# Moving the second batch's norm, keys and values into the first attention of a transformer block

## What was changed

- Batch 1's first norm is written to a buffer of its own (the space `S`, free after the weights are split), its transposes, keys and values go to the banks of the gate and up products instead of the score banks, and all of it stands between the steps of batch 0's attention. Its first two score units follow the first gate; the other ten stand at step 2 of the first body.
- The attention output is computed with tokens on the partitions, by `E` as the stationary operand, so it is no longer copied out and transposed.
- The second norm's split halves `Y2` have a place per batch parity; the copy of the second half (`move_second_half`) goes.
- ScalarE's copy of the up weights stands ahead of the exponentials. The down weights are centred in two parts on VectorE, and GpSimd makes their upper as well as their lower parts.
- Of 35 dummy products, 17 remain.
- The expert weights of both halves of batch 0 are transposed ahead of the first body. In the other bodies the last part of the previous batch's output moves ahead of the product of step 20, and the next batch's first norm is cut in quarters.

```diff
+SCORES_AT, SCORES_FIRST = 6, 2
+        Y2_h, Y2_l = sb("Y2_h", [P, 2, T], F32R), sb("Y2_l", [P, 2, T], F32R)
+        def first_norm(b):
+            return S[:, :, :].rearrange("p n (t d) -> p (n t) d", d=P) if b == 1 else Y
+        def front_bank(b, h, what):
+            return (UB if what == "keys" else GB)[h] if b == 1 else SC[h]
+        def gate_bank(b, h):
+            return [DB, GB[2]][h] if b == 0 else SC[1 - h]
...
# GpSimd, after the splits of the gate and up weights
+            pow_ln1(1, 0)
+            pow_ln1(1, 1)
             pow_attention(0, 0)
-            pool.wait_ge(wd_upper, 1)
-            lower_down(0, NC // 2)
+            key_products(1, 0)
+            key_products(1, 1)
             pow_ln2(0, 0)
             pow_attention(0, 1)
-            lower_down(NC // 2, NC - 1)
-            lower_down(NC - 1, NC, LASTC).then_inc(wd_split, 1)
+            pool.wait_ge(down_centred, 1)
+            split_down(0, DOWN_CUT)
             pow_ln2(0, 1)
-            pow_ln1(1, 0)
-            pow_ln1(1, 1)
-            key_products(1, 0)
-            key_products(1, 1)
+            pool.wait_ge(down_centred, 2)
+            split_down(DOWN_CUT, NC - 1)
+            split_down(NC - 1, NC, LASTC).then_inc(wd_split, 1)
...
# TensorE, the attention output
-                for j in range(j0, j1):
-                    u = UNITS.index((h, j))
-                    c0 = UNIT_COL[u]
-                    last = nc.tensor.matmul(SC[1 - h][:, c0:HALF], VP[:, u, :],
-                                            E[:, UNIT_AT[u]:UNIT_AT[u] + HALF - c0], start=j == 0, stop=j == end - 1)
+                for t in range(TPH):
+                    js = range(TPH * h + t + 1)
+                    for j in js:
+                        u = UNITS.index((h, j))
+                        at = UNIT_AT[u] + t * P - UNIT_COL[u]
+                        last = nc.tensor.matmul(SC[1 - h][:, t * P:(t + 1) * P], E[:, at:at + P], VP[:, u, :],
+                                                start=j == 0, stop=j == js[-1])
...
# TensorE, after the scores of batch 0
             max_row(0)
+            pe.wait_ge(wgu_split, 1)
             fill(2)
             max_all(0)
             fill(5)
-            attend(0, 0, 0, TPH)
             sum_all(0)
-            attend(0, 1, 0, 2)
-            oT(0, 0)
-            attend(0, 1, 2, NT)
-            oT(0, 1)
-            fill(14)
+            attend(0, 0)
+            attend(0, 1)
+            yT(1, 0)
+            yT(1, 1)
+            fill(6)
             y2T(0, 0)
-            fill(14)
+            keys(1, 0)
+            values(1, 0)
+            keys(1, 1)
+            values(1, 1)
             pe.wait_ge(wgu_split, 2)
             projections(0, 0)
             y2T(0, 1)
+            fill(4)
             gate(0, alone=True)
             projections(0, 1)
-            yT(1, 0)
-            projections(0, 2)
+            scores(1, 0)
+            scores(1, 1)
+            weightsT(0, 0, alone=True)
+            weightsT(0, 1, alone=True)
             body(1, True)
...
# VectorE, after the sums of batch 0
+            ln1_variance(1, 0)
+            ln1_variance(1, 1)
             epsilon(0)
-            centre_down()
+            centre_down(0)
             x1(0, 0)
-            ln1_variance(1, 0)
+            centre_down(1)
             x1(0, 1)
-            ln1_variance(1, 1)
+            yT(1, 0)
+            yT(1, 1)
             y2T(0, 0)
+            values(1, 0)
+            keys(1, 0)
+            values(1, 1)
+            key_terms(1)
             y2T(0, 1)
+            keys(1, 1)
             logits(0)
             dve.wait_ge(ramp_ready, 1)
             pick_experts(0)
+            expert_weights(0)
+            weightsT(0, 0)
+            weightsT(0, 1)
+            shift(1, 0)
+            shift(1, 1)
             product(0, 0)
-            expert_weights(0)
-            yT(1, 0)
             product(0, 1)
             body(1, True)
```

More of the change, by code:

```diff
@@ L46 @@
 NSH = NC - NR
+DOWN_CUT = 6
 def rows(c):
@@ L167, in sandwich, with second_norm_columns, key_scratch @@
         Wg_s, Wu_s = work[:, 0:FF], work[:, FF:2 * FF]
+        def first_norm(b):
+            return S[:, :, :].rearrange("p n (t d) -> p (n t) d", d=P) if b == 1 else Y
+        def second_norm_columns(b):
+            return TU[:, :, :].rearrange("p n t -> p (n t)") if b == 0 else YF[:, :]
+        def key_scratch(b):
+            flat = H[:, 2:4, :].rearrange("p n t -> p (n t)") if b == 1 else OT[:, :]
+            return flat.rearrange("p (t d) -> p t d", d=P)
         H_h, H_l = sb("H_h", [P, RING, HALF], F32R), sb("H_l", [P, RING, HALF], F32R)
@@ L315, in _ @@
             sp.dma_start(Wd_s[0:LASTC, NC - 1, :], swd[full * P:SHARED, :]).then_inc(wd_loaded, 16)
-            for b in range(1, NB):
-                sp.wait_ge(x_loaded, 16 * b)
+            for b in range(2, NB):
+                sp.wait_ge(x_loaded, 16 * (b - 1))
                 sp.dma_start(X[:, b, :, :], xt[b]).then_inc(x_loaded, 16)
@@ L422, in _, with split_down @@
             lower_gate_up(Wu_l, Wu_s, Wu_h).then_inc(wgu_split, 1)
-            def lower_down(c0, c1, r=P):
-                for c in range(c0, c1, 2):
-                    w = slice(c, min(c + 2, c1))
+            def split_down(c0, c1, r=P):
+                pairs = [slice(c, min(c + 2, c1)) for c in range(c0, c1, 2)]
+                for w in pairs:
+                    last = nc.gpsimd.tensor_copy(Wd_h[0:r, w, :], Wd_s[0:r, w, :])
+                step(last)
+                for w in pairs:
                     last = nc.gpsimd.tensor_tensor(Wd_l[0:r, w, :], Wd_s[0:r, w, :], Wd_h[0:r, w, :].bitcast(F32),
@@ L459, in body @@
             def body(b, first, last=False):
-                f = b - 1
+                f, at = b - 1, SCORES_FIRST if first else SCORES_AT
                 for k in range(STEPS):
@@ L467, in body @@
                         lower(f - 1, STEPS + k - LAG_H, False)
-                    if k == (8 if last else 20) and not first:
+                    if k == (8 if last else 19) and not first:
                         ffn_pow(f - 1, 1)
@@ L521, in transposes, with yT @@
                 return last
-            def yT(b, h, alone=False):
-                if h == 0 and not alone:
+            def yT(b, h):
+                if h == 0 and b > 1:
                     pe.wait_ge(lg_ready, b)
-                if h == 1 and not alone:
+                if h == 1 and b > 1:
                     pe.wait_ge(wT_ready, NH * (b - 1) + 1)
                 pe.wait_ge(y_ready, NH * b + h + 1)
-                transposes(SC[h], lambda t: Y[:, h * TPH + t, :]).then_inc(yT_ps, 1)
+                transposes(front_bank(b, h, "y"), lambda t: first_norm(b)[:, h * TPH + t, :]).then_inc(yT_ps, 1)
             def keys(b, h):
@@ L533, in keys @@
                 pe.wait_ge(ylo, NH * b + h + 1)
-                split3(SC[h][:, :], A_h[:, :], A_l[:, :], YT_h[:, c], YT_l[:, c]).then_inc(kk_ps, 1)
+                split3(front_bank(b, h, "keys")[:, :], A_h[:, :], A_l[:, :], YT_h[:, c], YT_l[:, c]).then_inc(kk_ps, 1)
             def values(b, h, alone=False):
-                bank = [GB[2], DB][h] if alone else SC[h]
-                pe.wait_ge(klo, NH * b + h + 1)
+                bank = [GB[2], DB][h] if alone else front_bank(b, h, "values")
+                pe.wait_ge(ylo if b == 1 else klo, NH * b + h + 1)
                 if alone:
@@ L551, in scores @@
                     pe.wait_ge(klo, u + 1)
+                elif u == 0 and b == 1:
+                    pe.wait_ge(lg_ready, b)
+                    pe.wait_ge(klo, NH * (b + 1))
+                elif u == 1 and b == 1:
+                    pe.wait_ge(y2lo, NH * b)
                 elif u == 0:
@@ L636, in gate_projection @@
                 tok = slice(g * HALF, (g + 1) * HALF)
[L637 to L640, removed]
+                if c == 0:
+                    pe.wait_ge(y2lo, NH * f + g + 1)
+                if s < 2:
+                    pe.wait_ge(v_ev, NH * 1 + s + 1)
+                if s == 2:
+                    pe.wait_ge(wT_ready, 2)
                 if s >= 3 and routed(s - 3):
@@ L689, in body @@
             def body(b, first, last=False):
-                f = b - 1
+                f, at = b - 1, SCORES_FIRST if first else SCORES_AT
                 for k in range(STEPS):
-                    if last or k not in (SCORES_AT + 1, SCORES_AT + 2):
-                        if last or k != SCORES_AT + 3 and (not first or k >= 5):
+                    if last or k not in (at + 1, at + 2):
+                        if last or k != at + 3 and (not first or k >= 2):
                             projections(f, k)
[L697 to L703, removed]
+                        if k >= LAG_D and (last or k not in (at + 3, at + 4)):
                             down(f, k - LAG_D, first)
@@ L706, in body @@
                             down(f - 1, STEPS + k - LAG_D, False)
-                    if k == 5:
+                    if k == 5 and not first:
```

(152 more changed lines are left out.)

112 lines of the change are left out of this document (47 added, 65 removed).

## What the kernel has to compute

```python
x = x + layernorm(attn(layernorm(x)))      # x: (4, 1024, 128)
x = x + layernorm(ffn(layernorm(x)))

def attn(x):
    q, k, v = x @ Wq + bq, x @ Wk + bk, x @ Wv + bv
    s = where(causal, q @ k.T / sqrt(128), -1e30)
    e = exp(s - max(s, axis=(-2, -1)))
    return (e / sum(e, axis=(-2, -1))) @ v

def ffn(x):                                # 8 experts, INTER = 176
    scores = softmax(x @ gate_w.T)
    topw, topi = top_k(scores, 2)
    w = scatter(topi, topw / sum(topw))
    y = sum_e w[:, e] * ((silu(x @ wg[e]) * (x @ wu[e])) @ wd[e])
    return y + (silu(x @ swg) * (x @ swu)) @ swd
```

## Where the time went without the edit

| | |
|---|---|
| median of 3 runs | 416.97 us (416.64 to 417.49) |
| the profiled execution's time | 417.06 us |
| its span | 415.3 us |
| TensorE products busy | 371.1 us (89%) |
| VectorE busy | 265.7 us (64%) |
| ScalarE busy | 267.1 us (64%) |
| GpSimd busy | 215.3 us (52%) |
| mean granted TensorE clock | 0.979 |

### Profiler output for the unedited kernel

One profiled execution on the slowest core, in us unless ns is written; L12 is line 12 of the kernel. 1 busy time (PEld: TensorE's weight loads), 2 busy tenths in 40 slices (PEclk: granted clock), 3 DMA queues, 4 the chain that ended last, 5 costly groups with the idle time before them and its releaser, 6 DMA issues.

```text
span 415.3 us, 5554 instructions
## 1 busy us (share of the span) xinstructions
PE 371.1 (89%) x1658; PEld 280.1 (67%) x1658; DVE 265.7 (64%) x592; ACT 267.1 (64%) x669; POOL 215.3 (52%) x239
## 2 busy tenths in 40 slices
PE   3889768998999989998997799998899899999992
PEld 2565545775577868765675688775587787887881
DVE  5567644955459894955559585856456685674761
ACT  4553767656597966655796866656598756655552
POOL 3906733610478675411577665420386475576762
PEclk9999998899999999999999989999999899999998
DMA  7710002930130004630220002830120004662000
GB/s 217 220 52 2 1 0 65 217 101 27 52 101 2 0 26 143 162 106 9 68 78 2 25 27 67 212 104 26 51 103 0 25 27 130 184 206 68 11 15 25
DMA packets 27181, 30.72 MB, mean 74 GB/s; under 512 B 3048, under 2 KB 15824, under 8 KB 27152
## 3 DMA queue, kind: packets, MB, share of 16 engines
q1 hardware_dynamic: 26576, 30.24, 25.4%
q10 hardware_dynamic: 576, 0.13, 0.2%
HBM read 28.14 MB, written 2.23 MB: 73 GB/s over the span
## 4 chain that ended last, share of the span: by engine, by line
PE 66%; DVE 16%; ACT 9%; issue 6%; POOL 2%; POOLq 0%; DVEq 0%; ACTq 0%
PE SC L595 7%; PE GB L285 5%; PE GB L287 5%; PE GB L286 5%; PE UB L285 5%; PE UB L286 5%; PE UB L287 5%; PE DB L673 5%; PE DB L670 5%; PE DB L671 5%; PE SC L520 3%; ACT Y L853 3%; PE SC L563 2%; ACT E L892 2%; DVE work L1256 2%
## 5 line engine op out<-in xcount | busy, mean ns | idle before, releaser
L450 POOL TENSOR_TENSOR H_l<-work,H_h 128x512 fp32r<-128x512 f32 (+1 forms) x112 | 144.4, 1292 | 148.2 <-ACT H_h L922 116.4
L922 ACT ACTIVATE H_h<-work 128x512 fp32r<-128x512 f32 (+1 forms) x112 | 70.1, 626 | 15.4 <-DVE work L1269 14.2
L1256 DVE TENSOR_TENSOR work<-UB,WS 128x512 f32<-128x512 f32 x88 | 60.4, 686 | 22.8 <-PE UB L287 21.8
L928 ACT ACTIVATE GB<-GB 128x512 f32<-128x512 f32 x88 | 51.4, 587 | 34.1 <-PE GB L287 33.5
L1269 DVE TENSOR_TENSOR work<-work,GB 128x512 f32<-128x512 f32 x88 | 60.4, 687 | 12.4 <-ACT GB L928 6.5
L285 PE MATMUL GB<-Y_h,Wg_h 128*128 128x512 f32 (+1 forms) x112 | 48.1, 429 | 0.4 <-DVE Y_l L1187 0.4
L285 PE MATMUL UB<-Y_h,Wu_h 128*128 128x512 f32 (+1 forms) x112 | 45.8, 409 | 2.6 <-DVE work L1271 1.8
L670 PE MATMUL DB<-H_h,Wd_h 128*128 128x512 f32 (+1 forms) x112 | 45.8, 409 | 0.2
L673 PE MATMUL DB<-H_l,Wd_h 128*128 128x512 f32 (+1 forms) x112 | 44.9, 401 | 0.4 <-POOL H_l L450 0.4
L671 PE MATMUL DB<-H_h,Wd_l 128*128 128x512 f32 (+1 forms) x112 | 45.0, 401 | 0.0
L287 PE MATMUL GB<-Y_h,Wg_l 128*128 128x512 f32 (+1 forms) x112 | 44.9, 401 | 0.0
(11 more groups left out here) (207 smaller groups left out, 707.2 us busy)
## 6 DMA issues: line engine op xcount, KB each, us to landing
WS<-wT_rows SPq DMA_DIRECT2D x32, 256.0 KB, 4.1
WS<-wT_rows SPq DMA_DIRECT2D x16, 224.0 KB, 4.5
WS<-wT_rows SPq DMA_DIRECT2D x16, 192.0 KB, 3.7
WS<-wT_rows SPq DMA_DIRECT2D x16, 160.0 KB, 4.1
WS<-wT_rows SPq DMA_DIRECT2D x16, 128.0 KB, 4.3
out<-X SPq DMA_DIRECT2D x8, 256.0 KB, 2.3
X<-in_L_attn_x SPq DMA_DIRECT2D x3, 512.0 KB, 3.7
WS<-wT_rows SPq DMA_DIRECT2D x16, 96.0 KB, 3.4
```

The source lines that it names most:

```text
L450: nc.gpsimd.tensor_tensor(H_l[0:r, q, :], H[0:r, q, :], H_h[0:r, q, :].bitcast(F32), ALU.subtract).then_inc(lo_ready, 1)
L922: nc.scalar.activation(H_h[0:r, k % RING, :], H[0:r, k % RING, :], ACT.Copy).then_inc(hi_ready, 1)
L928: nc.scalar.activation(GB[s % 3][:, :], GB[s % 3][:, :], ACT.Silu).then_inc(s_ready, 1)
L1256: v.tensor_tensor(TU[:, s % 2, :], UB[s % 2][:, :], WS[:, w, :], ALU.mult).then_inc(u_used, 1)
```

## On the chip

New time over old: 0.9527, so faster.

The changed kernel takes 397.25 us (median of 4 runs, 395.24 to 397.38) against 416.81 us before (4 runs, 414.78 to 417.49). The ratio is 0.9527, with a 95% interval of 0.9482 to 0.9572: 19.6 us less. The profiled execution's span goes from 415.3 to 395.4 us.

The account below looks back on a forecast made before the run. TensorE was taken to bound the kernel, busy 371.1 of 415.3 us. First body 5, attention output 3.5, earlier previous output 2, less 1 for the weights' wait, gave 9.5 us: 407.5 us predicted, range 402 to 413.

Parts of the forecast that it names:

- the three sources: Forecast gains: 5 us off the first body, 3.5 us from the direct attention output, 2 us from finishing the previous output earlier.
- finishing the previous output earlier should take 2 of the 3.9 us before the gate products: TensorE's waits before the gate products: finishing the previous output earlier was to remove 2 of 3.9 us.
- Batch 1 moved in front: 5 us off the first body, minus 1 us: Batch 1's norm, keys and values fill gaps before the first gate: 5 us gained, minus 1 us for the expert weights' wait.
- forecast: no earlier: First gate: expected no earlier, as batch 1's variances, 3.6 us on VectorE, stand ahead of the epsilon step.
- the weights' wait: The 2.90 us hole was expected to return as a wait for the expert weights: minus 1 us.
- The direct attention output: 3.5 us in all: Attention with tokens on partitions ends the copied output's round trip: about 2 us in three bodies, and 1.5 us of issue.
- as worked out: Direct attention output: 36 pairs of 128-column products at 0.11 us per record, 8.0 us, against 7.7 us and 0.9 us of transposes.

## Review

### Why the prediction was wrong

The forecast was 407.5 us, 402 to 413; measured were 397.25 us. The direction and the three sources were right, and the forecast gain of 9.5 us was half the measured one.

The main cause of the measured 19.6 us is the order of a few small steps around the gates of bodies 2 and 3 (a gate is here the product that scores the experts). It is worth about 8.4 us. Put alone into the kernel before, that order shortened the two stretches around these gates from 41.31 and 35.06 us to 35.63 and 32.28 us, and the kernel from 416.86 to 406.56 us; the rest of this difference, 1.9 us in the profiled execution, is a shorter lead-in that the order does not touch. Taken out of the changed kernel, the order cost 9.4 us. Next comes the part in front, batch 1 in the first attention. With the order and the old attention output put back in bodies 2 and 3, the kernel took 406.99 us, 9.0 us less than before, or 6.9 us less when counted from batch 0's row maximum on, which leaves the lead-in out. This includes the direct output of the first body, 2.5 us.

- **The step that failed: "finishing the previous output earlier should take 2 of the 3.9 us before the gate products".** The order was worth 8.4 us in the two stretches around the gates. The step missed three things. All of the 3.9 us went, not half. A second wait, 2.17 us ahead of the transposes of the previous output, went too; it stood in the list of waits and was not priced. And each of the two gate waits drew a slow stretch behind it: about 1.6 us of extra TensorE busy time in each of the two stretches, granted clock 0.96 and 0.95 before and 1.00 after. That makes 3.9 + 2.2 + 3.3 us, less 1.0 us of smaller waits that stand there now. With only the power step and the previous output put back, waits of 1.2 us returned at both gates and the kernel took 402.97 us, 5.7 us more, of which the two waits can account for only 2.4 us.
- **Why a small move does so much.** GpSimd's power step, which gives the previous output's norm its scale, was ready to run at about 228.7 us and ran at 232.68 us, since its list had a split ahead of it that waited for ScalarE, which was busy with the next norm. One place earlier in GpSimd's list, the step no longer waited for that split, and after the change VectorE's output started 1.9 us ahead of the gate (218.77 against 220.69 us). The Trainium skill, "Perfetto Trace Analysis", section "Tensor Engine Instruction (MATMUL, LD_WEIGHTS)", says that ScalarE, VectorE and GpSimd take their instructions strictly in order; the trace agrees, with 4 us between the squares and the step that needed them. The second wait hung on VectorE: the split that frees the bank for the transposes had its input at 216.9 us and ran at 224.46 us, behind the next norm's variances. It came back, with 1.8 us, when the whole order was put back, and did not with the power step and the output alone. The form of the attention output does not move the gate: from the start of body 2's stretch to its gate it takes 13.8 us before and 13.5 to 13.6 us with the order put back, under either output, and 8.6 us with the new order, under either output.
- **Batch 1 moved in front: 5 us off the first body, minus 1 us.** This came out near the forecast, 4.8 us for 4. When the last row maximum of batch 1 starts, at 97.80 us before and 84.69 us after, the kernel before has done four more steps of the experts' own products (gate, up and down), nine passes of 0.23 us each, or 8.3 us of work. That leaves 13.1 - 8.3 = 4.8 us. The first gate was 1.2 us later (forecast: no earlier), and the weights' wait came back in part, 1.5 us for the weights and 0.9 us for their transposes.
- **The direct attention output: 3.5 us in all.** The mechanism was right and the size too small. Where the output is formed with tokens on the partitions, the 72 product records of one body take 8.0 us, as worked out. In the first body the stage went from 10.5 us (100.39 to 110.89) to 8.0 us (87.81 to 95.84), and with the old output put back in bodies 2 and 3 these took 1.6 and 1.7 us more. That makes 5.8 us: the waits for epsilon and for the scaled values, 0.6 and 0.4 us in a body, went too, since the sum now stands behind a down product.

So of the 10 us between the forecast gain of 9.5 us and the measured one, about 6.4 us lie in the order (8.4 for 2), 2.3 us in the output (5.8 for 3.5) and 0.8 us in front (4.8 for 4); some 0.6 us are not placed. What in front carries its 4.8 us, the moved products, the split on GpSimd or the scores at step 2, was not separated.

### What to carry to other kernels

When a bottleneck engine shows a wait in an otherwise gapless stage, price it with what follows: here two waits of 1.2 us were followed by 1.7 and 2.8 us of extra busy time in slow products. Not every wait was: one of 2.17 us had none behind it. Follow the awaited step back through its own engine's list, and ask what stands ahead of it there that it doesn't need; moving the power step and the output one place each was worth 5.7 us in two bodies, where the rewritten attention output was worth 3.3 us. And list every wait of the stage: here a second one hung on another engine's list and went with the same reordering.

### What the runs showed that was not expected

- A short wait can be followed by the lower clock level, and a longer one need not be. With the order put back, and with the power step and the output alone put back, waits of 1.2 us at the gates and one of 1.8 us were each followed by some 3 to 6 us of products at 0.43 us spacing; between the 1.2 us waits and these stood 1.8 to 2.3 us of 8-column gate products. Behind the same gate products without a wait, no slow stretch came. But the kernel before had a wait of 2.17 us in body 2 with no slow product behind it. A wait of 1.84 us at the same transposes was followed by slow products when only the order was put back, and by none when the output was put back too. Why is open. The changed kernel has one such stretch left between its first gate and its last network: after a wait of 1.98 us in the first body the granted clock is 0.57 from 73.5 to 77.5 us.
- The lead-in varies between executions with the same instructions. In the changed kernel batch 0's first score products run at 0.43 us spacing until about 22.7 us; with the old output put back in later bodies they run at 0.23 us from 16.3 us on, and the row maximum comes 2.75 us earlier (27.52 against 30.27 us). Over seven profiles it started at 27.5 to 30.3 us. So medians of four runs that differ by 1 or 2 us are better compared from that point on.
- The granted clock does not show this. This is the view by stretches of the changed kernel, of those slow first products:

```profile
16.50:22.70 6.20, 6.16 (x20) 4.84 (x21) 2.85 (x6) 4.37 (x10) 6.20 (x10) 1.00 0.56 154
```

The clock stands at 1.00 there, while the 0.43 us spacing is that of the products from 238 to 241 us in the kernel before, where the granted clock is 0.50. At the start of this execution the spacing is the safer sign.
